# Line products moved wholly to VectorE, squares to ScalarE, and another order of the line stage's first steps

## The diff under test

GpSimd makes no line products any more. VectorE makes both halves in three operations on both points at once, twice as wide as before, into a scratch area at the front of `core.wide`, and subtracts. The squares of the difference are an activation of ScalarE, into the same area, and VectorE only sums them. In a step VectorE now makes the lines of block n - 2 right behind the combine of block n and ahead of its statistics, and sums the squares behind them; ScalarE has the squares ahead of the statistics' root. The statistics take four small operations in place of seven, with the scale and the epsilon in ScalarE's root. Among the first steps, the second late multiplication moves behind the first block's statistics, the late blocks' adds behind `invert`, and the add of the projected bias from step 1, ahead of block 2's combine, to step 2, behind block 2's statistics. The points lie in another order in their buffer. GpSimd runs no steps behind the last block.

```diff
@@ -184,6 +184,7 @@
     STEPS = 3
 
     def __init__(self, x, sb, sem):
+        self.eps = sb("eps", [P, 1])
         self.x, self.sem = x, sem
         self.parts, self.mean, self.gap = sb("parts", [P, 2, BT, 6]), sb("mean", [P, 2, BT]), sb("gap", [P, 2, BT])
         self.var, self.root, self.rstd = sb("var", [P, 2, BT]), sb("root", [P, 2, BT]), sb("rstd", [P, 2, BT])
@@ -210,16 +211,14 @@
             last = dve.bn_stats(parts[:, j, :], self.tile(n * BT + j))
         step(last)
         dve.tensor_tensor(mean, parts[:, :, 1], parts[:, :, 4], ALU.add)
-        dve.tensor_tensor(gap, parts[:, :, 1], parts[:, :, 4], ALU.subtract)
-        step(dve.tensor_tensor(var, parts[:, :, 2], parts[:, :, 5], ALU.add))
-        dve.tensor_scalar(mean, mean, 0.5, None, ALU.mult)
-        dve.tensor_tensor(gap, gap, gap, ALU.mult)
-        step(dve.tensor_scalar(var, var, 1.0 / D, EPS, ALU.mult, ALU.add))
-        dve.scalar_tensor_tensor(var, gap, 0.25, var, ALU.mult, ALU.add).then_inc(sem.var_ready, 1)
+        dve.tensor_tensor(var, parts[:, :, 2], parts[:, :, 5], ALU.add)
+        step(dve.tensor_tensor(gap, parts[:, :, 1], parts[:, :, 4], ALU.subtract))
+        step(dve.scalar_tensor_tensor(gap, gap, D / 4.0, gap, ALU.mult, ALU.mult))
+        dve.tensor_tensor(var, gap, var, ALU.add).then_inc(sem.var_ready, 1)
 
     def take_root(self, act, n, q):
         act.wait_ge(self.sem.var_ready, n + 1)
-        act.activation(self.root[:, q], self.var[:, q], ACT.Sqrt).then_inc(self.sem.root_ready, 1)
+        act.activation(self.root[:, q], self.var[:, q], ACT.Sqrt, scale=1.0 / D, bias=self.eps[:]).then_inc(self.sem.root_ready, 1)
 
     def invert(self, dve, n, q):
 
@@ -227,7 +226,7 @@
         dve.wait_ge(sem.root_ready, n + 1)
         dve.reciprocal(self.rstd[:, q], self.root[:, q]).then_inc(sem.inverse_ready, 1)
         dve.wait_ge(sem.inverse_ready, n + 1)
-        dve.scalar_tensor_tensor(self.shift[:, q], self.mean[:, q], -1.0, self.rstd[:, q], ALU.mult, ALU.mult).then_inc(sem.rstd_ready, 1)
+        dve.scalar_tensor_tensor(self.shift[:, q], self.mean[:, q], -0.5, self.rstd[:, q], ALU.mult, ALU.mult).then_inc(sem.rstd_ready, 1)
 
     def normalize(self, act, n, q, stage):
         act.wait_ge(self.sem.rstd_ready, n + 1)
@@ -1219,8 +1218,11 @@
     back = lent.region[:].rearrange("p (q j k d) -> p q j k d", q=2, j=BT, k=TOPK)
     rows_of = sb("rows_of", [P, 2, BT, TOPK], I32)
     xt = sb("xt", [P, DC, 1 + BW])
-    points = lent.spare[:].rearrange("p (q a b h c) -> p q a b h c", q=2, a=2 * BT, b=2, h=H)
-    line, other = sb("line", [P, 2 * BT * H, PL]), sb("other", [P, 2 * BT * H, PL])
+    points = lent.spare[:].rearrange("p (q b a h c) -> p q b a h c", q=2, a=2 * BT, b=2, h=H)
+    line = sb("line", [P, 2 * BT * H, PL])
+    flat = core.wide[:].rearrange("p a w -> p (a w)")
+    terms = flat[:, 0:2 * 2 * BT * H * PL].rearrange("p (b n c) -> p b n c", b=2, c=PL)
+    squares = flat[:, 0:2 * BT * H * PL].rearrange("p (n c) -> p n c", c=PL)
     size, inverse = sb("size", [P, 2 * BT * H]), sb("inverse", [P, 2 * BT * H])
     feats = lent.xnt[:].rearrange("p c n -> p (c n)").bitcast(FP16).rearrange("p (q s n r) -> p q s n r", q=2, s=2, r=HR)
     q_out, k_out = sb("q_out", [P, GROUPS, BW], FP16), sb("k_out", [P, GROUPS, BW], FP16)
@@ -1228,9 +1230,9 @@
 
     values = lambda q, j: v_out[:, q, j, :].rearrange("p (a n) -> p a n", a=2)[:, :, 0:H // 2 * HR].rearrange(
         "p a (h r) -> p a h r", r=HR)[:, :, :, 0:DH]
-    sem = semaphores(nc, tag, "weights_loaded stat_turn pick_turn stat_step var_ready root_ready inverse_ready rstd_ready picked first_added combined marked filled b_wide b_projected b_ready "
-                     "staged turned edge_ready xt_ready projected points_ready value_ready other_ready line_step squared "
-                     "size_ready parts_ready feats_ready late_up late_silu late_prod late_down late_added store_turn q_turned k_turned q_ready k_ready q_stored k_stored bo_added")
+    sem = semaphores(nc, tag, "weights_loaded stat_turn pick_turn stat_step var_ready root_ready inverse_ready rstd_ready picked first_added combined filled b_wide b_projected b_ready "
+                     "staged turned edge_ready xt_ready projected points_ready value_ready line_step squared measured "
+                     "subtracted size_ready parts_ready feats_ready late_up late_silu late_prod late_down late_added store_turn q_turned k_turned q_ready k_ready q_stored k_stored bo_added")
     v_stored, fetched = ring_semaphores(nc, f"{tag}_v_stored", 2), ring_semaphores(nc, f"{tag}_fetched", 2 * BT)
     stats = Statistics(x, sb, sem)
     WEIGHTS = 16 * 10
@@ -1266,19 +1268,6 @@
                 load_first[n](sp)
 
     def gpsimd(pool):
-        def halves(n, q):
-            if has_block(n, 1):
-
-                pool.wait_ge(sem.points_ready, BT * n)
-                if after(n, 2):
-                    pool.wait_ge(sem.squared, n - 1)
-                p1, p2 = points[:, 1 - q, :, 0, :, :], points[:, 1 - q, :, 1, :, :]
-                o = other[:].rearrange("p (a h) c -> p a h c", h=H)
-                spread = lambda ap, m: ap.to_broadcast([P, 2 * BT, H, m])
-                pool.tensor_tensor(o[:, :, :, 0:3], p1[:, :, :, 1:4], spread(p2[:, :, :, 0:1], 3), ALU.mult)
-                pool.tensor_tensor(o[:, :, :, 3:5], p1[:, :, :, 2:4], spread(p2[:, :, :, 1:2], 2), ALU.mult)
-                pool.tensor_tensor(o[:, :, :, 5:6], p1[:, :, :, 3:4], p2[:, :, :, 2:3], ALU.mult).then_inc(sem.other_ready, 1)
-
         def step(n, q, r):
             if has_block(n, 0):
 
@@ -1292,9 +1281,8 @@
                         pool.indirect_dma_start(out=back[:, q, j, k, :], out_offset=None, in_=y_slots,
                                                 in_offset=bass.IndirectOffsetOnAxis(ap=rows_of[:, q, j, k:k + 1], axis=0)
                                                 ).then_inc(fetched[q * BT + j], 16)
-            halves(n - 1, 1 - q)
-
-        block_steps(pool, step, 2)
+
+        block_steps(pool, step, 0)
 
     def add_bias(pool, b):
         pool.wait_ge(sem.b_ready, 1)
@@ -1451,13 +1439,12 @@
         def points_and_values(n, q, r):
 
             if after(n, 2):
-                act.wait_ge(sem.other_ready, n - 1)
-                act.wait_ge(sem.squared, n - 1)
+                act.wait_ge(sem.subtracted, n - 1)
                 act.wait_ge(v_stored[q], 16 * BT * r)
             for j in range(BT):
                 act.wait_ge(sem.projected, BT * n + j + 1)
-                act.activation(points[:, q, j:2 * BT:BT, :, :, :].rearrange("p a b h c -> p a (b h c)"),
-                               bank[2 + j][:, 0:2 * P].rearrange("p (a n) -> p a n", a=2), ACT.Copy).then_inc(sem.points_ready, 1)
+                act.activation(points[:, q, :, j:2 * BT:BT, :, :].rearrange("p b a h c -> p a b (h c)"),
+                               bank[2 + j][:, 0:2 * P].rearrange("p (a b n) -> p a b n", a=2, b=2), ACT.Copy).then_inc(sem.points_ready, 1)
                 act.activation(values(q, j), bank[2 + j][:, 2 * P:].rearrange("p (a h d) -> p a h d", a=2, d=DH), ACT.Copy
                                ).then_inc(sem.value_ready, 1)
 
@@ -1468,10 +1455,13 @@
                 transposed(n - 1)
             if has_block(n, 3):
                 features(n - 3)
+            if has_block(n, 2):
+                act.wait_ge(sem.subtracted, n - 1)
+                act.activation(squares, line[:], ACT.Square).then_inc(sem.squared, 1)
             if has_block(n, 0):
                 stats.take_root(act, n, q)
             if has_block(n, 2):
-                act.wait_ge(sem.squared, n - 1)
+                act.wait_ge(sem.measured, n - 1)
                 act.activation(size[:], size[:], ACT.Sqrt).then_inc(sem.size_ready, 1)
             if has_block(n, 0):
                 if after(n, 2):
@@ -1482,14 +1472,15 @@
 
         block_steps(act, step, 2)
 
-    STEPS = 9
+    STEPS = 7
 
     def vector(dve):
         dve.memset(feats, 0.0)
         dve.memset(xt[:], 0.0)
-        dve.memset(goes_on[:], 1.0).then_inc(sem.marked, 1)
-        dve.wait_ge(sem.marked, 1)
-        dve.memset(goes_on[:, 0:BLOCKS:BLOCKS // BATCH], 0.0).then_inc(sem.filled, 1)
+        dve.memset(stats.eps[:], EPS)
+        by_batch = goes_on[:].rearrange("p (b n) -> p b n", b=BATCH)
+        dve.memset(by_batch[:, :, 1:], 1.0)
+        dve.memset(by_batch[:, :, 0:1], 0.0).then_inc(sem.filled, 1)
         dve.wait_ge(sem.filled, 2)
 
         def multiply(i):
@@ -1510,24 +1501,27 @@
         multiply(0)
         dve.wait_ge(sem.weights_loaded, WEIGHTS)
         dve.tensor_copy(b_v_wide[:], b_v[:].rearrange("p (c o) -> p c o", o=1).to_broadcast([P, DC, P])).then_inc(sem.b_wide, 1)
-        multiply(1)
 
         def step_block(n, q, r):
             if has_block(n, 0):
                 combine(n, q, r)
+            if has_block(n, 2):
+                measure_lines(n - 1, q)
+            if has_block(n, 0):
                 dve.wait_ge(sem.combined, n + 1)
```

(36 more changed lines are left out.)

## The program it belongs to

```python
_PAIRS = [(0, 1), (0, 2), (0, 3), (1, 2), (1, 3), (2, 3)]

def exterior(p1, p2):
    parts = [p1[..., i] * p2[..., j] - p1[..., j] * p2[..., i] for i, j in _PAIRS]
    L = jnp.stack(parts, axis=-1)
    n = jnp.maximum(jnp.linalg.norm(L, axis=-1, keepdims=True), 1e-12)
    return L / n

def attn(x, ...):                 # x is layer-normed
    q1 = (x_bigram @ W1_q).reshape(B, T, H, 4)    # H = 16; x_bigram = [x, row before]
    q2 = (x_bigram @ W2_q).reshape(B, T, H, 4)
    L_q = exterior(q1, q2)
    L_k = exterior(k1, k2)        # k1, k2 from x @ W1_k, x @ W2_k
    JL_k = L_k @ _J6.T
    attn = jnp.einsum('bqhc,bkhc->bhqk', L_q, JL_k) * scale
    attn = softmax(where(causal, attn, -inf))
    v = x @ W_v + b_v
    return einsum(attn, v) @ W_o + b_o

x = x + 0.5 * ffn(layernorm(x))
x = x + attn(layernorm(x))
x = x + 0.5 * ffn(layernorm(x))
```

## Where the time went without the edit

| | |
|---|---|
| time, median of 3 runs | 1250.36 us (1249.9 to 1250.79) |
| time of the profiled execution | 1250.66 us |
| its span in the profile | 1248.8 us |
| busy, share of the span | PE 1063.8 us (85%), PEld 570.9 us (46%), DVE 795.9 us (64%), ACT 878.0 us (70%), POOL 455.3 us (36%) |
| mean granted clock of TensorE | 0.955 of full speed |

### Profiler output for the unedited kernel

One profiled execution on the slowest core, in us unless ns is written; L12 is line 12 of the kernel. 1 busy time (PEld: TensorE's weight loads), 2 busy tenths in 40 slices (PEclk: granted clock), 3 DMA queues, 4 the chain that ended last, 5 costly groups with the idle time before them and its releaser, 6 DMA issues.

```text
span 1248.8 us, 23626 instructions
## 1 busy us (share of the span) xinstructions
PE 1063.8 (85%) x7486; PEld 570.9 (46%) x7486; DVE 795.9 (64%) x1647; ACT 878.0 (70%) x1297; POOL 455.3 (36%) x555
## 2 busy tenths in 40 slices
PE   3997999877778787888888888898888998999996
PEld 2456999745445211221212222222112467898854
DVE  7797777656998433333253646545587689777855
ACT  2335777625666999889998889998999326677620
POOL 1003666365762232411110212411111515677755
PEclk9998999988998799999999999999999999999998
DMA  7901555443665311020101103020100484566654
GB/s 257 297 16 51 162 171 164 136 118 102 195 187 182 116 33 49 10 60 5 43 26 31 39 17 115 10 84 11 43 14 1 143 262 124 155 189 178 175 173 143
DMA packets 125717, 133.78 MB, mean 107 GB/s; under 512 B 13224, under 2 KB 111888, under 8 KB 125616
## 3 DMA queue, kind: packets, MB, share of 16 engines
q1 hardware_dynamic: 109056, 90.95, 22.9%
q0 software_dynamic: 14448, 39.47, 11.6%
q10 hardware_dynamic: 2112, 2.10, 0.5%
HBM read 80.43 MB, written 52.04 MB: 106 GB/s over the span
## 4 chain that ended last, share of the span: by engine, by line
PE 31%; ACT 18%; issue 17%; DVE 12%; POOL 1%; DVEq 1%; DMA 0%; ACTq 0%
ACT wide L1963 17%; PE banks L1847 6%; PE banks L2300 5%; PE banks L2225 4%; PE banks L1822 3%; PE banks L1861 3%; DVE x_res L1541 2%; PE banks L2312 2%; PE banks L2234 2%; PE banks L1314 1%; PE banks L2288 1%; POOL f_stage L2417 1%; DVE attn_lines_parts L210 1%; DVE x_res L2031 1%; DVEq L2508 1%
## 5 line engine op out<-in xcount | busy, mean ns | idle before, releaser
L1963 ACT ACTIVATE wide<-banks 128x1536 f32<-128x1536 f32 (+1 forms) x448 | 507.8, 1275 | 45.3 <-PE banks L1822 44.3
L1847 PE MATMUL banks<-wide,attn_attend_v_now 128*32 128x512 f32 (+3 forms) x2560 | 308.8, 564 | 0.0
L1979 POOL TENSOR_SCALAR_AFFINE_SELECT wide<-wide 128x512 f32<-128x512 f32 (+2 forms) x176 | 88.8, 519 | 431.8 <-ACT wide L1963 431.2
L1822 PE MATMUL banks<-attn_attend_q_now,attn_attend_k_now 32*128 32x512 f16 (+3 forms) x1280 | 162.3, 362 | 81.2 <-ACT wide L1963 78.6
L1822 PEld LDWEIGHTS banks<-attn_attend_q_now,attn_attend_k_now 32*128 32x128 f16 x1280 | 43.4, 91 | 349.6 <-ACT wide L1963 305.3
L625 POOL DMA_INDIRECT f_region<-xn_rows,f_token_of x79 | 79.0, 1000 | 135.2 <-DVE f_token_of L844 92.3
L2300 PE MATMUL banks<-f_xnt 128*128 128x128 f32 x752 | 102.7, 280 | 10.0 <-DVE f_more L2526 8.6
L2016 DVE RECIPROCAL below<-below 128x512 f32<-128x512 f32 x32 | 107.3, 3353 | 1.1
L2031 DVE TENSOR_TENSOR x_res<-banks,x_res 128x512 f32<-128x512 f32 x30 | 20.7, 691 | 130.8 <-PE banks L1861 130.8
L2011 DVE COPY sums<-banks 128x512 f32<-128x512 f32 x32 | 22.1, 692 | 121.7 <-PE banks L1847 120.8
L2300 PEld LDWEIGHTS banks<-f_xnt 128*128 128x128 f32 x752 | 92.3, 193 | 15.7 <-issue 10.8
(11 more groups left out here) (364 smaller groups left out, 1840.0 us busy)
## 6 DMA issues: line engine op xcount, KB each, us to landing
y_half<-f_xnt SPq DMA_DIRECT2D x94, 128.0 KB
y_slots<-wide SPq DMA_DIRECT2D x79, 128.0 KB
attn_v<-f_more SPq DMA_DIRECT2D x32, 256.0 KB, 2.9
attn_attend_v_now<-attn_v SPq DMA_DIRECT2D x32, 256.0 KB, 3.0
x_res<-L_attn_x SPq DMA_DIRECT2D x8, 512.0 KB, 7.6
xn_rows<-f_w_all SPq DMA_DIRECT2D x8, 512.0 KB, 2.8
attn_q<-attn_lines_q_out SPq DMA_DIRECT2D x8, 512.0 KB, 3.5
attn_k<-attn_lines_k_out SPq DMA_DIRECT2D x8, 512.0 KB, 4.4
```

The source lines that it names most:

```text
L1822: last = pe.matmul(score[i % SLOTS][:, j, c0:QW], k_now[rows, kt * P:(kt + 1) * P], q_now[rows, qc * QW + c0:(qc + 1) * QW], start=True, s ...
L1847: last = pe.matmul(out_bank[qc][rows, c0:QW], v_now[:, kt, rows], probs[:, place_of[HG * u + h], c0:QW], start=(kt == 0), stop=(u == last_ ...
L1963: act.activation(probs[:, at:at + n, c0:QW], score[i % SLOTS][:, 0:n, c0:QW], ACT.Exp, scale=SCALE).then_inc(sem.exp_done, 1)
L1979: pool.affine_select(out=part, in_=part, compare_op=ALU.is_ge, fill=0.0, base=0, pattern=[[0, end - begin], [1, P]], channel_multiplier=-1 ...
```

## Expected

VectorE was taken to set the line stage's pace, at 16.85 us a step; 12 us from five steps plus 9 us at the start minus 2.5 us at the end gave 18.5 us, so 1232 us, range 1222 to 1244 us.

## Timing with the edit

Faster: a run takes 1.7% less time than it did.

The changed kernel takes 1229.71 us (median of 9 runs, 1223.66 to 1233.45) against 1249.62 us of the kernel before (median of 10 runs): ratio 0.9833, 95% interval 0.981 to 0.9856, so 1.7% faster. The profiled execution took 1228.88 us, its span is 1227.0 us.

The account below looks back on a forecast made before the run.

Parts of the forecast that it names:

- The adds: Line stage, each loop step: a block's four first adds fall from 3.50 us to 1.67 us without GpSimd's products, 1.83 us less.
- The rest of a step: VectorE's loop step: squares' 0.96 us and about 0.3 us of statistics go, products add 0.7 us; net with adds 2.4 us.
- The growth of the products: VectorE's three line products double in width: 0.57 us at 384 wide, 0.96 us at 768, an estimated 0.7 us in all.
- the tiny operations and the pause of the statistics: VectorE's statistics in each step: three tiny operations and a pause go, about 0.3 us less.
- The start: First steps: third block's work goes before the bias add, first block's combine before the second late multiplication; 9 us earlier.
- Two parts that simply add up: Line stage: the five steps' 12 us and the start's 9 us were summed as separate gains.
- The end: End of the line stage: nothing overlaps the squares, which wait on ScalarE behind its copies; 2.5 us lost.
- The sum: Whole line stage: 12 + 9 - 2.5 = 18.5 us, after which attention simply starts earlier.
- The way to a slower kernel: Loop steps: wide products at double time and late ScalarE squares add over 2 us each, 1255 us; chance of slower 0.04.

## Afterwards

### Why the prediction was right

Forecast were 1232 us, by 12 us from five loop steps, 9 us from the start and 2.5 us lost at the end; measured were 1229.71 us. The main cause of the gain is that GpSimd makes no line products any more: they had slowed VectorE's adds beside them, and four adds of every step fell from 3.50 us to 1.67 us. With GpSimd's products put back the kernel took 1240.36 us. The other half is the order of the first steps: with the old order put back it took 1240.17 us. The products also stood ahead of fetches in GpSimd's queue, but the fetches held up are no part of the gain as far as the runs show: the kernel before has no wait of VectorE for fetched rows in this stage, and with the products put back these waits are 4.6 us, against 7.2 us in the changed kernel.

- **The adds: right, and the cause is shown.** The step said that the first four adds of a block, 3.50 us, were slow only because GpSimd's products ran beside them, and would take 1.67 us. They take 1.67 us. With GpSimd's products put back into a tile that nobody reads, and VectorE's work untouched, they took 3.50 us again, the five steps grew from 71.98 us to 81.68 us, and the time from 1229.71 us to 1240.36 us. This is about half of the gain. The Trainium skill, SBUF — State Buffer, section "Who interferes with whom", says that a VectorE instruction with two SBUF inputs contends with a GpSimd instruction that reads SBUF; the trace agrees, 875 ns an add beside the products against 417 ns.
- **The rest of a step: right in the sum, off in a term.** The growth of the products was put at 0.7 us a step and is 1.0 us (2.27 us against 1.27 us). The 768-wide one takes 0.96 us as assumed; the narrower two, 0.87 us and 0.63 us, were taken for too little. That eats what the squares save on VectorE (1.0 us). What the tiny operations and the pause of the statistics give, about 0.5 us, was put at 0.3 us, so the step shrank by 2.37 us (16.77 to 14.40), forecast 2.4 us. In other words, without the relief of the adds the step would hardly have become shorter.
- **The start: right in kind, mis-sized.** Forecast 9 us, measured 12.4 us up to the fourth block's combine. The step named the wait of 9.4 us before the bias add, and the late multiplication in the way of the first block's combine. With only the bias add put back, the fourth block's combine began 3.4 us later; with all of the old order put back it began 13.0 us later. The difference, 9.6 us, is the late multiplication and adds, which had kept the first block's normalizing, and TensorE behind it, waiting 7.3 us (3.05 us after).
- **Two parts that simply add up: not refuted.** The prediction counted the steps and the start as independent. Each part undone in the changed kernel costs about half of the gain: 10.7 us with GpSimd's products put back, 10.5 us with the old order put back. The order alone in the kernel before brought 6.3 us (1243.98 us); by the ratios the two parts alone make 1.56% and the whole 1.67%, the same within the noise. In the traces the attention began 3.2 us and 9.4 us earlier with one part and 20.55 us with both, which looks like a gain that the parts make only together. But the 3.2 us are from an execution of 1249.74 us, 5.8 us above that kernel's median: there the fourth block's combine began 9.6 us earlier and then waited 4.8 us for rows, since GpSimd first waited 6.6 us for the points and fetched behind its products, while TensorE ran at a granted clock of 0.51 from 268 to 275 us. With the products put back in the changed kernel, at 1.00, GpSimd waited 2.4 us, and the combine began at 295.66 without a wait, 1.7 us later than with GpSimd free. So the start's gain doesn't need GpSimd free; whether it does at the lower clock stays open.
- **The end: right in kind.** The step said that nothing overlaps the squares at the end, where they wait on ScalarE behind its copies: 2.5 us lost. Measured were 3.7 us lost in this trace, and VectorE waits 4.0 us and 4.2 us for these squares in the two last steps. How much of the 3.7 us is theirs isn't shown, since this stretch also goes with TensorE's clock: with the order alone changed, and so with the old end, it took 21.28 us at a granted clock of 0.84, against 19.46 us at 0.91 in the kernel before; with the old order put back and the squares on ScalarE it took 21.13 us at 0.99, against 23.14 us at 0.85 in the changed kernel. At like clocks the new end costs 1.9 us (0.84 and 0.85) or 2.9 us (0.91, and 22.38 us at 0.90 with the products put back). With the squares back on VectorE and the rest of the change kept it still took 20.84 us at 0.92, so not all of the loss need be the squares.
- **The sum: in part by luck.** The start brought 3.4 us more than forecast and the end took 1.2 us more, so two errors partly cancel; in the traces the whole stage gained 20.55 us where the sum said 18.5 us.
- **The way to a slower kernel didn't come.** It was that the wide products would run at double their time, and ScalarE's squares late. The three products take 2.23 us with no product of GpSimd beside them, and the squares end 0.85 us before they are wanted, at 315.93, in the loop. With the squares back on VectorE the five steps took 4.8 us more, the attention began 2.9 us later, and the time, 1231.52 us, can't be told from that of the changed kernel.

What stays open: every kernel has one trace, so a difference of a few us between two traces can be that of two executions. The time from the table load to the end of the span differed by several us between these kernels (836 us to 841 us), with nothing changed there. That is as large as the smaller parts are, so for the squares and the bias add only the traces of the stage speak.

### What to carry to other kernels

Work that is given to an idle engine isn't free if it slows the busy engine beside it: compare the same instruction with and without the other engine's work beside it, four adds at 3.50 us and four at 1.67 us in one step, before counting the move as a gain. A transfer that is issued late isn't a loss by itself: here one that began 5.1 us later cost nothing, since the engine that used its rows didn't wait for them. And to tell whether two changes add up, undo each in the new kernel and time it, 10.7 us and 10.5 us of 20 here, and see that a traced execution's time is near its kernel's median before its trace is read against the sum.

### What the runs showed of the hardware that was not expected

VectorE's products can also slow GpSimd, though GpSimd only issues fetches there. GpSimd's timeline after, beside VectorE's products from 297.30 on:

```profile
296.01 1.01 POOL L1281 DMA_INDIRECT f_region<-y_slots,attn_lines_rows_of  x1 [0.30 <-issue]
297.32 3.02 POOL L1281 DMA_INDIRECT f_region<-y_slots,attn_lines_rows_of  x1 [0.30 <-issue]
300.64 0.95 POOL L1281 DMA_INDIRECT f_region<-y_slots,attn_lines_rows_of  x1 [0.30 <-issue]
```

An indirect fetch that mostly takes 0.95 us to issue took 3.02 us where it began with the three products and the difference, which end at 300.52; one step later it was 3.03 us, and the longest of the 64 was 1.61 us before. It doesn't happen each time: at 283.64 a fetch beside the same products took 0.95 us. It costs nothing here, since in the loop no combine waits for its rows. The Trainium skill, SBUF — State Buffer, section "Who interferes with whom", infers that such two-input operations of VectorE don't hold up GpSimd's writing of descriptors; for an indirect fetch, which also reads its row numbers from SBUF, these measurements say that they can. Whether the read is the reason wasn't tried.

TensorE's granted clock at the start depends on more than its wait. The mean from 268 to 275 us was 0.54 of full speed before, so nearly all of it at the lower level of 1.2 GHz, behind a wait of 7.30 us, and 1.00 after, 2.4 GHz throughout, behind one of 3.05 us; the sixteen matmuls of the second late block took 5.48 us and 3.62 us. But with the order alone the wait was 3.18 us, the clock 0.51 and the matmuls took 5.67 us. So 1.9 us of the start's 12.4 us came with a clock that this order didn't bring in every trace: it was 1.00 in the changed kernel and in the three that put back the products, the squares or the bias add, and 0.51 in this one.
